# An embedding tower: gather indices loaded once, row buffers refilled group by group, dense rows ahead of the id broadcast

### Which function is being tuned?

```python
# 2048 samples, 26 tables of 1000 to 125000 rows x 128, float32
e = jnp.stack([tbl_f[ids[:, f]] for f in range(26)], axis=1)
combined = jnp.concatenate([dense[:, None, :], e], axis=1)     # 2048 x 27 x 128
inter = jnp.einsum('bnd,bmd->bnm', combined, combined)
z = jnp.concatenate([dense, inter[:, TRIU_I, TRIU_J], dense], axis=1)
h = jnp.maximum(z @ W_top1 + b_top1, 0.0)                      # 607 -> 512
h = jnp.maximum(h @ W_top2 + b_top2, 0.0)                      # 512 -> 256
y = h @ W_top3                                                 # 256 -> 1
```

### What does the change do?

The gather indices of all 16 tiles lie in one buffer, loaded by two DMAs during start-up, in place of one small load for each tile in the loop. GpSimd's loop is written out, and each group of slots is gathered as soon as the same group of the step before is transposed, in place of all 18 after the last group. In the SyncE loop the two dense loads, each with its wait for a transposed group, now come before the wait and the broadcast of `ids_wide`. `pairs` moves into a part of the staging buffer that is no longer in use by then. The orders of TensorE, ScalarE and VectorE are as they were.

```diff
-            load_ids(0, 0)
+            sp.dma_start(idx[:, 0, :], cold_ids[:, 0, :]).then_inc(first_idx_loaded, 16)
 
             sp.dma_start(ids_wide[:, 0:1, :], hot_ids[0:1, 0:SB].partition_broadcast(P)).then_inc(first_ids_loaded, 16)
...
             load_whole(1)
+            sp.dma_start(idx[:, 1:TILES, :], cold_ids[:, 1:TILES, :]).then_inc(idx_loaded, 16)
             load_dense(0, 0)
-            load_ids(0, 1)
             load_dense(0, 1)
...
             with sp.Fori(0, STEPS - 1) as i:
-                sp.wait_ge(onehot_ready, (i + 1) * HOT)
-                load_ids_wide(i + 1)
                 for side in range(SIDES):
-
-                    for q, group in enumerate(GROUPS):
-                        gathered = len([slot for slot in group if slot])
-                        sp.wait_ge(rows_loaded[side][q], i * (16 * gathered) + 16 * gathered)
-                    load_ids(i + 1, side)
-
                     k, count = filled(i, side, 0)
                     sp.wait_ge(bankT_full[k], count)
                     load_dense(i + 1, side)
+
+                sp.wait_ge(onehot_ready, (i + 1) * HOT)
+                load_ids_wide(i + 1)
...
-            def gather(i, side):
-                for q, group in enumerate(GROUPS):
-                    for slot in group:
-                        if slot:
-                            f = slot - 1
-                            nc.gpsimd.indirect_dma_start(
-                                rows[side][:, slot, :], None, cold[f][:, :],
-                                bass.IndirectOffsetOnAxis(ap=idx[side][:, f:f + 1], axis=0),
-                            ).then_inc(rows_loaded[side][q], 16)
-
-            for side in range(SIDES):
-                pool.wait_ge(idx_loaded[side], 16)
-                gather(0, side)
-            with pool.Fori(1, STEPS) as i:
+            def gather_group(i, side, q):
+                for slot in GROUPS[q]:
+                    if slot:
+                        f = slot - 1
+                        nc.gpsimd.indirect_dma_start(
+                            rows[side][:, slot, :], None, cold[f][:, :],
+                            bass.IndirectOffsetOnAxis(ap=idx[:, i * SIDES + side, f:f + 1], axis=0),
+                        ).then_inc(rows_loaded[side][q], 16)
+
+            for i in range(STEPS):
                 for side in range(SIDES):
-                    pool.wait_ge(idx_loaded[side], i * 16 + 16)
-
-                    k, count = filled(i - 1, side, len(GROUPS) - 1)
-                    pool.wait_ge(bankT_full[k], count)
-
-                    nc.gpsimd.sem_inc(gathers_begun, 1)
-                    gather(i, side)
+                    if i == 0 and side == 0:
+                        pool.wait_ge(first_idx_loaded, 16)
+                    elif i == 0 and side == 1:
+                        pool.wait_ge(idx_loaded, 16)
+                    for q in range(len(GROUPS)):
+                        if i > 0:
+                            k, count = filled(i - 1, side, q)
+                            pool.wait_ge(bankT_full[k], count)
+                        gather_group(i, side, q)
...
-        pairs = sb("pairs", [P, PLACES])
...
-        stages = sb("stages", [P, max(sum(widths), B)])
+        stages = sb("stages", [P, max(sum(widths), B + PLACES)])
         y_row = stages[0:1, 0:B]
+        pairs = stages[:, B:B + PLACES]
```

More of the change, by code:

```diff
@@ L110, in sem @@
             return ctx.enter_context(nc.semaphore(name))
-        idx = [sb(f"idx{s}", [P, NC - 1], int32) for s in range(SIDES)]
+        idx = sb("idx", [P, TILES, NC - 1], int32)
         rows = [sb(f"rows{s}", [P, NC, D]) for s in range(SIDES)]
@@ L147, in dlrm_tower @@
         bankH = [pb(f"bankH{k}") for k in range(2)]
-        idx_loaded = [sem(f"idx_loaded{s}") for s in range(SIDES)]
-        gathers_begun = sem("gathers_begun")
+        first_idx_loaded = sem("first_idx_loaded")
+        idx_loaded = sem("idx_loaded")
         dense_loaded = [sem(f"dense_loaded{s}") for s in range(SIDES)]
@@ L190, in dlrm_tower @@
         y_stored = sem("y_stored")
-        ids_t = cold_ids.rearrange("(t p) f -> t p f", p=P)
         dense_t = dense.rearrange("(t p) d -> t p d", p=P)
@@ L250, in _ @@
         def _(sp):
[L251 to L254, removed]
             def load_dense(i, side):
@@ L813 @@
     arrays = {
-        "cold_ids": ids[:, cold], "hot_ids": ids[:, hot].T, "dense": dense,
+        "cold_ids": ids[:, cold].reshape(-1, P, len(cold)).transpose(1, 0, 2), "hot_ids": ids[:, hot].T, "dense": dense,
         **{f"tbl_{f}": tables[f] for f in range(N_TABLES)},
```

### What did one profiled run look like?

One profiled execution on the slowest core, in us unless ns is written; L12 is line 12 of the kernel. 1 busy time (PEld: TensorE's weight loads), 2 busy tenths in 40 slices (PEclk: granted clock), 3 DMA queues, 4 the chain that ended last, 5 costly groups with the idle time before them and its releaser, 6 DMA issues.

```text
span 721.1 us, 14317 instructions
## 1 busy us (share of the span) xinstructions
PE 370.9 (51%) x6130; PEld 335.2 (46%) x6130; DVE 247.9 (34%) x788; ACT 145.0 (20%) x213; POOL 276.9 (38%) x295
## 2 busy tenths in 40 slices
PE   2054523294361994129730595308950198313997
PEld 1054412194351893029630495207950197303986
DVE  2364505073320537007440266104370072600742
ACT  1021502022030132002500043000430025100352
POOL 6470174501726007730277104770067400773000
PEclk9565755598565797559955698557975599655999
DMA  4545711103211021210212034220222104210000
GB/s 89 141 129 168 80 51 35 42 9 65 51 27 52 2 63 51 52 32 8 69 51 55 15 34 58 52 54 0 57 50 54 36 0 66 54 51 25 0 4 2
DMA packets 31484, 34.89 MB, mean 48 GB/s; under 512 B 7850, under 2 KB 26340, under 8 KB 31460
## 3 DMA queue, kind: packets, MB, share of 16 engines
q1 hardware_dynamic: 22244, 15.66, 11.6%
q0 software_dynamic: 9216, 18.89, 10.2%
HBM read 34.52 MB, written 0.01 MB: 48 GB/s over the span
## 4 chain that ended last, share of the span: by engine, by line
PE 37%; issue 35%; DMA 8%; another core or an unknown queue 8%; ACT 5%; SPq 3%; DVE 3%; ACTq 0%; DVEq 0%
PE bankT L349 16%; PE gram L380 10%; ACT featT L553 4%; DMA stages<-in_tbl 3%; SPq L270 3%; DMA square<-in_tbl 3%; PE bankH L395 3%; PE bankH L396 2%; PE bankH L397 2%; DMA ids_wide<-in_hot_ids 2%; PE bankT L365 2%; DVE onehot L676 2%; PE bankH L467 1%; SPq L276 1%
## 5 line engine op out<-in xcount | busy, mean ns | idle before, releaser
L317 POOL DMA_INDIRECT rows<-in_tbl,idx x288 | 276.1, 959 | 378.9 <-DMA idx<-in_cold_ids 234.1
L676 DVE TENSOR_SCALAR onehot<-ids_wide,row_no 125x256 fp32r<-125x256 int32 x528 | 150.6, 361 | 331.5 <-PE bankT L349 268.8
L380 PE MATMUL gram<-featT 128*32 128x26 f32 x4096 | 77.2, 204 | 234.8 <-issue 217.3
L380 PEld LDWEIGHTS gram<-featT 128*32 128x32 f32 x4096 | 61.2, 120 | 252.4 <-issue 246.1
L349 PE MATMUL bankT<-onehot,table_high 125*128 125x256 f32 x528 | 147.4, 313 | 50.7 <-DVE table_low L662 42.7
L349 PE MATMUL bankT<-onehot,table_low 125*128 125x256 f32 x528 | 142.5, 304 | 0.0
L349 PEld LDWEIGHTS bankT<-onehot,table_high 125*128 125x128 f32 x528 | 113.2, 214 | 55.6 <-DVE table_low L662 30.0
L349 PEld LDWEIGHTS bankT<-onehot,table_low 125*128 125x128 f32 x528 | 113.5, 215 | 0.0
L553 ACT COPY featT<-bankT 128x512 f32<-128x512 f32 (+1 forms) x64 | 67.2, 1164 | 71.8 <-remote 49.9
L365 PE MATMUL bankT<-ident,rows 128*128 128x128 f32 x304 | 48.5, 302 | 28.2 <-ACT featT L553 23.3
L575 ACT COPY featT<-bankT 128x256 f32<-128x256 f32 x64 | 38.4, 718 | 88.9 <-PE bankT L349 88.9
(11 more groups left out here) (76 smaller groups left out, 312.0 us busy)
## 6 DMA issues: line engine op xcount, KB each, us to landing
ids_wide<-in_hot_ids SPq DMA_DIRECT2D x7, 1024.0 KB
rows<-in_tbl,idx POOLq DMA_INDIRECT x288
stages<-in_tbl SPq DMA_DIRECT2D x3, 500.0 KB
rows<-in_dense SPq DMA_DIRECT2D x16, 64.0 KB, 11.6
hid_whole<-in_tbl SPq DMA_DIRECT2D x2, 500.0 KB
square<-in_tbl SPq DMA_DIRECT2D x2, 500.0 KB
ids_wide<-in_hot_ids SPq DMA_DIRECT2D x1, 896.0 KB
stages<-in_tbl SPq DMA_DIRECT2D x1, 625.0 KB
```

Of the source, the lines that this page charges most:

```text
L317: nc.gpsimd.indirect_dma_start(rows[side][:, slot, :], None, cold[f][:, :], bass.IndirectOffsetOnAxis(ap=idx[side][:, f:f + 1], axis=0),). ...
L380: last = nc.tensor.matmul(gram[a * S:(a + 1) * S, g, 0:N - 1], x[:, at:at + S], x[:, at + 1:at + N], start=True, stop=True)
L676: last = nc.vector.tensor_scalar(onehot[h % OH][0:R, c, :], ids_wide[0:R, h, :], row_no[0:R, c:c + 1], None, ALU.is_equal)
```

### How fast was the old version?

| what | before |
|---|---|
| timed, median of 3 (lowest to highest) | 461.99 us (460.21 to 462.63) |
| profiled execution, span | 721.1 us |
| mean granted TensorE clock in it | 0.723 of full speed |
| TensorE matmul busy | 370.9 us (51%) |
| VectorE busy | 247.9 us (34%) |
| ScalarE busy | 145.0 us (20%) |
| GpSimd busy, 288 gathers | 276.9 us (38%), 0.96 us each and 0.30 us between two |

### Faster or slower?

Run time went up by 22.3%.

| what | before | after |
|---|---|---|
| timed, median (lowest to highest), 4 runs each | 461.1 us (459.14 to 462.63) | 564.12 us (562.41 to 565.88) |
| ratio to before, 95% interval | | 1.2227 [1.217, 1.2284] |
| profiled execution, span | 721.1 us | 560.6 us |
| mean granted TensorE clock in it | 0.723 | 0.808 |
| TensorE matmul busy | 370.9 us | 330.9 us |

The change made the kernel 103 us slower. The trace after is as long as the timed runs (560.6 against 562.41 us for that execution), so it can be read as it stands; the trace before can't.

What follows compares the result with a forecast made beforehand. The prediction took each step to be bound by the path from the id broadcast through VectorE to layer 2 on TensorE. Six loop steps x 16 us plus 10 us in step 0 gave 462 + 106 = 568 us, range 545 to 592.

Steps and rivals of the forecast that it cites:

- No slack on the path from the ids to layer 2: Loop step: VectorE already waits 7.87 us for ids, TensorE idles 6.86 us, so layer 2 moves from 448.45 to about 464.5.
- The broadcast lands about 15.4 us after its issue: SyncE's 1 MB id broadcast: issued at 424.10 in the trace before, its ids landed at 439.48, about 15.4 us later.
- It goes out 16 us later: SyncE queue: the id broadcast moves from 424.10 to behind side 1's dense load at 439.75, 16 us later.
- Six loop steps at 16 us and an estimated 10 us in step 0: Whole kernel: 96 us lost over six loop steps, plus an estimated 10 us where the broadcast went out during start-up.
- Refilling row buffers earlier, with all indices loaded at once, buys almost nothing: GpSimd's gathers: a step's 36 need only about 45 us and TensorE never waits for rows, so almost no gain.
- The trace's long waits of the gram products are the profile's own: TensorE: 217.3 us of issue waits belong to the profile; a step is 85.1 us traced, about 52 us timed.
- The strongest way to the other side: Timed steps held by GpSimd's late gathers, broadcast hidden: steps near 45 us, 49 us less, about 413 us; faster 0.05.

### Why was the prediction right?

The main cause is that the 1 MB broadcast of the next step's ids was moved behind both dense loads in the SyncE queue, so it goes out 16.1 us later in every step: 13.26 us after the step's first dense load, not 2.85 us before it. With only the broadcast put back ahead of the dense loads, and the rest of the change kept, the kernel took 455.8 us, not 564.12. With only that reordering made in the kernel before, it took 561.02 us beside 459.2. With the broadcast between the two dense loads, and the rest of the change kept, it took 486.02 us.

- *No slack on the path from the ids to layer 2.* It held. VectorE's fixed order makes one-hots before it splits hidden layer 1, and TensorE's fixed order has layer 2 next; neither can do other work meanwhile. With only the broadcast put back TensorE idled 8.11 us ahead of layer 2, after the change 23.09 us. Because there is a wait here with the broadcast in its old place too, every added microsecond of delay was paid in full: a step takes 49.7 us with the broadcast put back and 65.9 us after the change, 16.2 us more for 16.1 us of later issue.
- *The broadcast lands about 15.4 us after its issue, and would do so at its new place.* It held: in the steps read, the ids were in use 15.1 us after their issue after the change, with gathers beside the broadcast, and 16.0 us (279.40 less 263.43) with the broadcast put back.
- *It goes out 16 us later.* It held, though it was read from a trace that the prediction itself took to be stretched, without saying where the stretch lay. That stretch of the step was sound: from the broadcast to the second dense load it is 15.65 us in the trace before and 15.5 us with the broadcast put back.
- *Six loop steps at 16 us and an estimated 10 us in step 0.* The sum held. The traces with the broadcast put back and after the change differ by 106.3 us in span (454.3 and 560.6). Counted by the first dense load of each step (72.33, 116.55 and 365.31 us for the first, the second and the seventh with the broadcast put back; 73.10, 127.76 and 457.23 after the change), step 0 is 10.4 us longer, the five steps behind it 16.1 us each, and the rest up to the end 14.4 us; 0.8 us is lost before. The 10 us of step 0 had no working behind it, so it was luck that it came so near. The sum was 106 us and the kernel lost 103. The rest of the change, worth 3.4 us with the broadcast in its old place, fits that difference; whether it is worth as much beside the late broadcast the runs don't tell, since the whole change (ratio 1.2227 [1.217, 1.2284]) and the reordering alone (1.2255 [1.2181, 1.2329]) can't be told apart.
- *Refilling row buffers earlier, with all indices loaded at once, buys almost nothing.* It held in size: 0.7% (455.8 against 459.2 us, ratio 0.9929 [0.9897, 0.9961]). After the change GpSimd waited 136.7 us for TensorE's transposes. The 234.1 us that it used to wait for its indices looked like a large prize on the page, but 36 gathers at 1.25 us are 45 us of a step of about 50, and TensorE's list of waits has none for gathered rows; an engine that waits on an input and is in time nonetheless costs nothing. Which part made the 3.4 us was not tried.
- *The trace's long waits of the gram products are the profile's own; a timed step is about 52 us.* The 52 us was a little high: with the broadcast put back a step takes 49.7 us, and the kernel before is only 3.4 us longer in all. The waits were that one execution's own, and not those of every profile: it took 721.1 us where the timed runs took 461.1, while the other four traces, each within 2 us of the timed run of the same execution, have at most 27.0 us of such waits. What brought them about stays open.
- The strongest way to the other side, that steps were held by late gathers and would shorten by 7 us each, is refuted: with the broadcast in its old place the earlier gathers saved 3.4 us in all, not 49.

The Trainium skill, "DMA: Bandwidth & Descriptors", section "Rules for kernel authors", says to issue a DMA early, compute, and wait on its semaphore late. The three places of the broadcast agree: issues at -2.85, +0.59 and +13.26 us in the step gave 49.7, 53.9 and 65.9 us a step.

### What carries over to other kernels?

In a queue that issues in order, a transfer inherits every wait that stands ahead of it: before moving one down, read which semaphore it would then stand behind and when that comes in the step, and follow the fixed orders of the engines from its landing to the next thing that the busiest engine does. If the consumer already waits for that transfer, there is no slack, and the delay is paid one for one in each step. A long wait in the list (234.1 us here) says little by itself: ask what waits for the engine that waits. And compare the span of a trace with the timed runs before any stretch of it is taken as a length.

The same reading shows where time was to be had. Even with the broadcast in its old place TensorE idled 8.11 us ahead of layer 2, because VectorE waited for ids. SyncE in turn waited 178.3 us in that kernel for VectorE to finish the one-hots that read the one buffer of ids, before it could issue the next broadcast. A second buffer would let the broadcast go earlier; no run tried it, and with 45 us of gathers in a step of 49.7 GpSimd would leave less than 5 us a step to win (an estimate from those two numbers).

### What did the runs show of the hardware?

A small transfer issued just behind the large one landed late. In the kernel before, the 64 KB dense load of side 0 went out some 4 us after the 1 MB broadcast (424.10 and 428.03 in one step). The median time from issue to landing of dense loads, by its list of DMA issues (issues, KB each, us to landing), was:

```profile
rows<-in_dense SPq DMA_DIRECT2D x16, 64.0 KB, 11.6
```

and after the change, with the broadcast behind the dense loads, by the same list:

```profile
rows<-in_dense SPq DMA_DIRECT2D x16, 64.0 KB, 1.9
```

If the median holds for the load issued at 428.03, it landed at 439.6, about when VectorE had the broadcast ids (439.48). For the dense rows it made no difference, since no engine's list of waits has them. The small index loads (9 KB) show the same: 12.8 us in the median in the kernel before, where they were issued behind the broadcast, and 1.6 us with the reordering alone, where they went ahead of it. In the step of the broadcast at 424.10 GpSimd's first gather began at 440.41, when its indices had come. So the 234.1 us for which GpSimd waited were in part the broadcast's doing too.

One-hots were slower while GpSimd gathered. After the change the first 26 of a step ran beside gathers and took 8.04 us, one every 309 ns; the last 24 ran while GpSimd sat idle and took 6.40 us, one every 267 ns:

```profile
381.25 6.40 DVE L663 TENSOR_SCALAR onehot<-ids_wide,row_no 125x256 fp32r<-125x256 int32 x24 [0.74 <-PE bankT L336]
```

With the reordering alone, in the kernel whose gathers begin only after a side's last transpose, GpSimd sat idle during the first 26, and they took 6.92 us, one every 266 ns. With the broadcast put back both groups ran beside gathers, 8.26 us for the first 26 and 7.49 us for the last 24:

```profile
255.76 7.49 DVE L662 TENSOR_SCALAR onehot<-ids_wide,row_no 125x256 fp32r<-125x256 int32 x24 [0.53 <-PE bankT L335]
```

In the trace of the kernel before gathers ran beside the first 26 as well (7.85 us), but not beside the last 24:

```profile
502.66 6.39 DVE L676 TENSOR_SCALAR onehot<-ids_wide,row_no 125x256 fp32r<-125x256 int32 x24 [0.73 <-PE bankT L349]
```

So by these traces refilling earlier cost VectorE 0.4 us of a step ahead of layer 2 and 1.1 us at its end. The Trainium skill, "SBUF — State Buffer", section "Who interferes with whom", tells of a port pair that VectorE and GpSimd share under an exclusive lock, and says that a VectorE instruction with one SBUF input contends for it only in certain modes; a slowdown beside gathers would fit, but no run here shows the mode or the cause.

The gram products of step 0 waited while the first loop broadcast was under way. After 193 of their 256 records TensorE's timeline has a gap; with the broadcast put back:

```profile
86.41 1.07 PE L366 MATMUL gram<-featT 128*32 128x26 f32 x63 [7.37 <-issue]
```

and with the broadcast between the dense loads:

```profile
90.68 1.07 PE L367 MATMUL gram<-featT 128*32 128x26 f32 x63 [12.42 <-issue]
```

Those ids were in use from 84.00 and 88.17 us on, and the wait ended 2.4 and 2.5 us after that. After the change, where the broadcast had not yet been issued, the same wait was 1.14 us. That TensorE's own instructions came late behind the broadcast would fit, but no run shows it. Most of this lies in the shadow of the wait for the ids, but not all: once done with its first one-hots, VectorE waited 1.05 us more for the gram products in either trace. It happens once in a run.
